# Eight buffers instead of four for the prefix's x in the first gated stage of an attention and feed-forward layer

## The chip, the cores and the metric

The kernel runs on the 8 cores of one Trainium2 chip, all with the same program and different data. The metric is the device time in microseconds of the slowest core, the median of several executions; lower is better. The cores exchange nothing: a pair of cores shares a sequence of the batch, and each core of the pair works out by itself what it needs of the sequence's first half.

## The reference

The input x is (4, 4096, 1024), f32. It is layer-normalised once, and two branches are added to it: a "phase memory" branch with cumulative sums along the sequence, and a gated feed-forward branch.

```python
xn = _layernorm(x)
x  = x + attn(xn, ...) + ffn(xn, ...)

# attn
magnitude = sigmoid(xn @ W_mag.T + b_mag) * 5.0
phi = random_phases * position * 0.01
mem_r = cumsum(magnitude * xn * cos(phi), axis=1)      # along the sequence
mem_i = cumsum(magnitude * xn * sin(phi), axis=1)
acc_mag = cumsum(magnitude, axis=1)
# retrieval with phi + xn @ W_q.T + b_q, layer norm of the 4096 wide context,
# then W1 (2048) with gelu, W2 (1024), and xn is added
# ffn
h = silu((xn @ w1.T) * s1) * ((xn @ w2.T) * s2)        # 4096 wide, the gated stage
h = gelu((h @ h1.T) * s); h = gelu((h @ h2.T) * s)
return (h @ w3.T) * s3
```

## The kernel before

Each core owns 2048 positions (half a sequence). Features lie on the 128 partitions, positions on the free axis in chunks of C = 512. The feed-forward branch runs in two passes (`ps`) of M = 1024 positions, and each pass goes through the stages gated (F), H1, H2, W3, W1, W2. The cumulative sums also need totals over the first half of the sequence, the "prefix": its four chunks of 512 positions are numbered n = 2 to 5 (n = 0, 1 are the core's own chunks of pass 0). Their x comes from HBM as `xp_fm`, in pieces of 128 features x 512 positions f32, 256 KB each, b = 0 to 7 per chunk.

The prefix work is threaded into pass 0 by block. In the first gated stage a block t is one m of `fseq` with both halves h: two half-blocks (i = 2t, 2t + 1), each of 16 matmuls for the gate and the value. Every block takes one slot of weights (`wst`, four slots, filled by POOL's queue, a slot free again when its block is done). ScalarE makes the silu of each half-block and VectorE the product (L1370), which goes to hA, the stage's output; TensorE may start the gate matmuls of half-block i when product i - 3 is done, and the value matmuls when silu i - 2 is done.

Each piece of a prefix chunk is used twice, each time freshly loaded:

- "st" (statistics): VectorE casts it (L1022), ScalarE squares it (L797), and TensorE sums both with a matmul against ones (L587, L589), one block later. The table `CAST_AT` places these: chunk 2 in blocks 3 to 10, chunk 3 in blocks 14 to 21, one piece a block; chunks 4 and 5 in blocks 32 to 35 and 40 to 43, two a block.
- "bd" (build): VectorE normalises it in place and writes the bf16 result (L1085, L1087). `BUILD_AT` places these: chunk 2 in blocks 13 to 16 and chunk 3 in blocks 24 to 27, two pieces a block; chunks 4 and 5 in blocks 38, 39, 46, 47, four a block.

From block 17 on every other block also has a side group of eight matmuls (L579) on the built pieces. The list `xq` holds all 64 uses in their order; in the stretch from block 13 it runs: two builds in 13; two builds and one statistics piece each in 14, 15 and 16; one statistics piece each in 17 to 21. Use i goes to place i % 4 of four places in hB (f32 columns 16 to 19 times C), and its load waits until use i - 4 is over.

SP's queue issues the loads of x and, between them, the stores of the residual (`resd`, 16 of them, L402; VectorE makes residual e in block e + 2). SP works strictly in order: a load that waits holds back all that is behind it. Ahead of the loop it issues vecs, the core's own x (eight loads), positions, and the loads of blocks 0 to 3. In the loop over t it first calls `x_for(t + 4)`, then stores residual t - 2. The place of the residuals in hB is overwritten by the first Gelu of H1, in block 32, where ScalarE waits for all 16 stores.

Of the kernel before, what the change touches and what calls it, by code (L numbers as in the profile page):

```python
# [17 lines left out]
C = 512  # L18
# [34 lines left out]
def casts_of(tile):  # L53

    for n, (t0, per) in CAST_AT.items():
        if t0 <= tile < t0 + 8 // per:
            return [(n, (tile - t0) * per + i) for i in range(per)]
    return []
# [9 lines left out]
def builds_of(tile):  # L68
    for n, (t0, per) in BUILD_AT.items():
        if t0 <= tile < t0 + 8 // per:  # L70
            return [(n, (tile - t0) * per + i) for i in range(per)]
    return []
# [76 lines left out]
def build_program():  # L149
# [53 lines left out]
    hAf = hA.bitcast(F32)  # L203
    hBf = hB.bitcast(F32)
# [5 lines left out]
    def sem(name):  # L210
        return es.enter_context(nc.semaphore(name))
# [1 line left out]

    ld_vec, ld_pos = sem("ld_vec"), sem("ld_pos")
    ld_x0 = [sem(f"ld_x0_{i}") for i in range(8)]
    ld_xr = [sem(f"ld_xr{i}") for i in range(4)]
    ld_xq = [sem(f"ld_xq{i}") for i in range(3)]
    ld_w = [sem(f"ld_w{i}") for i in range(4)]
    ld_ws = [sem(f"ld_ws{i}") for i in range(2)]
# [26 lines left out]
    n = 0  # L246
# [12 lines left out]
    xq = []  # L259
    for t in range(48):  # L260
        for nb in builds_of(t):
            xq.append(("bd",) + nb)
        for nb in casts_of(t):
            xq.append(("st",) + nb)
    xq_at = {what: i for i, what in enumerate(xq)}
    xq2 = []
    for n in (6, 7):
        xq2 += [("st", n, b) for b in range(8)] + [("bd", n, b) for b in range(8)]
# [2 lines left out]
    def xb_done(n, b):  # L271

        if n == 1:
            return a_xb, b + 1
        return v_xb, (b + 1 if n == 0 else (n - 1) * 8 + b + 1)

    def x_in(kind, n, b):

        if n < 2:
            e = n * 8 + b  # L280
            return hBf[:, e * C:(e + 1) * C], ld_x0[e // 2], 16
        if n < 6:
            i = xq_at[kind, n, b]
            o = (16 + i % 4) * C
            return hBf[:, o:o + C], ld_xr[i % 4], 16 * (i // 4 + 1)
        i = xq2_at[kind, n, b]
        return (P, K, Y)[i % 3][:, :], ld_xq[i % 3], 16 * (i // 3 + 1)


    def ap3(tensor, off, dims):  # L290
        return bass.AP(tensor, off, [list(d) for d in dims])

    def x_rows(nm, chunk, b, count):

        return ap3(dr[nm], chunk * 128 * 8 * C + b * C, [[8 * C, 128], [1, count * C]])
# [66 lines left out]
    def _(sync):  # L362
# [4 lines left out]

        def load_xr(kind, n, b):
            i = xq_at[kind, n, b]
            if i >= 4:  # L370
                k4, n4, b4 = xq[i - 4]
                if k4 == "st":
                    sync.wait_ge(*xb_done(n4, b4))
                    sync.wait_ge(a_xsq, n4 * 8 + b4 + 1)
                else:
                    sync.wait_ge(v_xn, n4 * 8 + b4 + 1)
            buf, s, _v = x_in(kind, n, b)
            sync.dma_start(out=buf, in_=x_rows("xp_fm", n - 2, b, 1)
                           ).then_inc(s, 16)

        def load_pos(src, off):
            sync.dma_start(out=POS[:], in_=ap3(dr[src], off, [[T, 128], [1, C]])).then_inc(ld_pos, 16)

        def x_for(t):
            if t in (33, 41):
                i = (t - 25) // 8
                sync.wait_ge(v_y, 8 * i)
                load_pos("pos_p", i * C)
            for nb in builds_of(t):
                load_xr("bd", *nb)  # L390
            for nb in casts_of(t):
                load_xr("st", *nb)

        load_pos("pos_p", 0)
        for t in range(4):
            x_for(t)
        for t in range(32):
            x_for(t + 4)
            e = t - 2
            if 0 <= e < 16:  # L400
                sync.wait_ge(v_res, e + 1)
                sync.dma_start(out=ap3(dr["resd"], (e % 8) * 128 * T + (e // 8) * C, [[T, 128], [1, C]]),  # L402
                               in_=hBf[:, e * C:(e + 1) * C]).then_inc(st_res, 16)
# [8 lines left out]
        for ps in range(2):  # L412
# [37 lines left out]
            def load_xq(i):  # L450
                kind, n, b = xq2[i]
                buf, s, _v = x_in(kind, n, b)
                sync.dma_start(out=buf, in_=x_rows("x_fm", n - 4, b, 1)).then_inc(s, 16)
# [315 lines left out]
    def _(scalar):  # L769
# [9 lines left out]
        def ln1_square(kind, n, b):  # L779
            e = n * 8 + b  # L780
            buf, s, v = x_in(kind, n, b)
            scalar.wait_ge(s, v)
            if n >= 4:
                if e == 32:
                    scalar.wait_ge(mm_ln1, 32)
                elif e == 48:
                    scalar.wait_ge(v_s2, 16)
                if n > 4 or b >= 3:
                    scalar.wait_ge(v_sqa, 7 * (n - 4) + max(b - 2, 0))
                scalar.activation(out=sq_slot(b) if b else S2, in_=buf, func=AF.Square).then_inc(a_xsq, 1)  # L790
                return
            if e >= 3:
                scalar.wait_ge(mm_ln1, e - 2)
            xb, sq = pair(e)
            if n == 1:
                scalar.activation(out=xb, in_=buf, func=AF.Copy).then_inc(a_xb, 1)
            scalar.activation(out=sq, in_=buf, func=AF.Square).then_inc(a_xsq, 1)  # L797
# [739 lines left out]
```

## Time and profile before

| | us |
|---|---|
| median of 3 runs | 3213.96 (3213.21 to 3393.26) |
| the profiled execution | 3212.34 |
| its span on the slowest core (core 3) | 3210.8 |
| spans of all cores | 3204.8 to 3210.8 |
| TensorE busy on core 3 | 3179.3 (99%) |
| VectorE, ScalarE, POOL busy | 1207.7, 855.1, 314.4 |

The span runs from the first to the last instruction of a core; the execution's own time is 1.5 us longer. Shares are of the span. "Granted clock" is the share of TensorE's full clock that the chip allowed. In the views, L and a number is a line of the kernel; PE is TensorE, PEld its weight loads, DVE VectorE, ACT ScalarE, POOL GpSimd, SPq SP's queue. The time in square brackets behind an instruction is how long its engine stood idle just before it and what ended that.

### The profile page before, as it was taken

The numbers are of one execution on the slowest core, as the hardware profiler recorded it, in microseconds if no ns is written. First come the engines' busy times: TensorE is split into PE (matmuls) and PEld (weight loads), VectorE is DVE, ScalarE is ACT, GpSimd is POOL, SyncE is SP. The second block draws the span as 40 slices with busy tenths as digits, with TensorE's granted clock in tenths as the row PEclk, the third lists the DMA queues.
The fourth block names the chain that finished last, engine by engine and source line by source line (L and its number), as shares of the span: only waits on it lengthen the run. The fifth ranks groups of instructions, "written<-read, shape, count | busy, mean of one in ns | idle before, by whom it ended". The sixth has DMA issues, their size and how long they took to land.

```text
span 3210.8 us, 40054 instructions; the slowest of 8 cores (3204.8 to 3210.8 us)
## 1 busy us (share of the span) xinstructions
PE 3179.3 (99%) x14672; PEld 1436.6 (45%) x14672; DVE 1207.7 (38%) x2148; ACT 855.1 (27%) x1261; POOL 314.4 (10%) x596
## 2 busy tenths in 40 slices
PE   7999999999999999999999999999999999999999
PEld 2444444444444444444444444444444444444444
DVE  5564545236565640633226665664000000044001
ACT  3233544334444331012204434443100000000000
POOL 1111101001101100000011110110000000000000
PEclk9999999999999999999999999999999999999999
DMA  6876665556666665987675666666444444498444
GB/s 138 136 145 113 120 128 100 87 94 102 103 106 98 106 110 96 233 174 144 129 141 92 100 96 103 102 103 105 78 74 78 76 75 79 74 207 197 74 79 105
DMA packets 141023, 361.35 MB, mean 113 GB/s; under 512 B 13600, under 2 KB 30112, under 8 KB 140832
## 3 DMA queue, kind: packets, MB, share of 16 engines
q0 software_dynamic: 85248, 251.70, 50.3%
q1 hardware_dynamic: 47136, 90.32, 11.0%
q10 hardware_dynamic: 8448, 16.78, 1.7%
q8 instruction: 121, 1.98, 0.3%
q14 instruction: 70, 0.57, 0.1%
HBM read 568.46 MB, written 41.94 MB: 190 GB/s over the span
## 4 chain that ended last, share of the span: by engine, by line
PE 97%; DMA 1%; DVE 1%; issue 1%; ACT 0%; DVEq 0%; SPq 0%; ACTq 0%
PE ps L692 55%; PE ps L740 14%; PE ps L659 12%; PE ps L721 7%; PE ps L579 5%; PE ps L763 3%; DMA hB<-xp_fm 1%; DMA hB<-x_fm 0%; PE ps L587 0%; PE ps L589 0%; ACT hB L898 0%; DVE tY L1072 0%; DVE tRA L1072 0%; DVE tRB L1072 0%; DVE hA L1370 0%
## 5 line engine op out<-in xcount | busy, mean ns | idle before, releaser
L692 PE MATMUL ps<-hA,wst 128*128 128x512 bf16 x4096 | 892.9, 379 | 0.0
L692 PE MATMUL ps<-hB,wst 128*128 128x512 bf16 x4096 | 888.5, 379 | 0.0
L692 PEld LDWEIGHTS ps<-hB,wst 128*128 128x128 bf16 x4096 | 400.8, 98 | 483.3
L692 PEld LDWEIGHTS ps<-hA,wst 128*128 128x128 bf16 x4096 | 400.8, 98 | 483.3
L659 PE MATMUL ps<-xnt,wst 128*128 128x512 bf16 x2048 | 452.9, 381 | 11.9 <-DVE xnt L1074 6.5
L740 PE MATMUL ps<-hB,wst 128*128 128x512 bf16 x2048 | 442.7, 379 | 0.0
L659 PEld LDWEIGHTS ps<-xnt,wst 128*128 128x128 bf16 x2048 | 200.8, 98 | 257.9 <-issue 20.7
L740 PEld LDWEIGHTS ps<-hB,wst 128*128 128x128 bf16 x2048 | 200.4, 98 | 241.6
L519 POOL DMA_DIRECT2D wst<-h_t x256 | 135.3, 528 | 1635.7 <-PE ps L692 1582.2
L1452 DVE SCALAR_TENSOR_TENSOR alt<-ps,vec,alt 128x512 f32<-128x512 f32 x32 | 22.6, 746 | 683.5 <-PE ps L721 678.6
L943 ACT ACTIVATE hA<-ps,vec 128x512 bf16<-128x512 f32 x128 | 81.0, 684 | 690.4 <-PE ps L692 690.4
L943 ACT ACTIVATE hB<-ps,vec 128x512 bf16<-128x512 f32 x128 | 81.0, 684 | 541.8 <-PE ps L692 541.8
L721 PE MATMUL ps<-hA,wst 128*128 128x512 bf16 x1024 | 221.3, 379 | 0.0
L776 ACT ACT_TABLE_LOAD x157 | 201.4, 1283 | 7.1 <-DVE hbm L1013 4.3
L986 ACT ACTIVATE hA<-ps,vec 128x512 bf16<-128x512 f32 x64 | 40.5, 683 | 544.0 <-PE ps L740 544.0
L1370 DVE SCALAR_TENSOR_TENSOR hA<-ps,vec,hB 128x512 bf16<-128x512 f32 x128 | 95.8, 749 | 173.9 <-PE ps L659 131.8
L898 ACT ACTIVATE hB<-ps,vec 128x512 f32<-128x512 f32 x128 | 86.8, 683 | 273.1 <-PE ps L659 272.0
L721 PEld LDWEIGHTS ps<-hA,wst 128*128 128x128 bf16 x1024 | 100.2, 98 | 120.8
L1467 DVE TENSOR_TENSOR hA<-ps,hA 128x512 f32<-128x512 f32 x32 | 20.7, 686 | 315.5 <-PE ps L763 315.5
L519 POOL DMA_DIRECT2D wst<-w_t x112 | 59.1, 528 | 715.3 <-PE ps L740 400.0
L579 PE MATMUL ps<-xnt,wsd 128*128 128x512 bf16 x512 | 121.0, 379 | 0.0
L763 PE MATMUL ps<-hA,wst 128*128 128x512 bf16 x512 | 110.8, 379 | 0.0
(175 smaller groups left out, 1897.7 us busy)
## 6 DMA issues: line engine op xcount, KB each, us to landing
wst<-h_t POOLq DMA_DIRECT2D x256, 512.0 KB, 5.2
wst<-w_t POOLq DMA_DIRECT2D x112, 512.0 KB, 6.0
wst<-fw_t POOLq DMA_DIRECT2D x128, 256.0 KB, 5.4
hB<-xp_fm SPq DMA_DIRECT2D x64, 256.0 KB, 6.5
wsd<-wmag_t POOLq DMA_DIRECT2D x64, 256.0 KB, 6.4
ctxd<-alt SPq DMA_DIRECT2D x32, 512.0 KB, 6.8
hB<-ctxd ACTq DMA_DIRECT2D x16, 1024.0 KB, 40.1
wsd<-wq_t POOLq DMA_DIRECT2D x32, 256.0 KB, 5.3
```

What stands on the lines that cost most here:

```text
L519: gpsimd.dma_start(out=wst[:, s * 2048:(s + 1) * 2048], in_=ap3(wd, m * 128 * IN + half * 2048, [[IN, 128], [1, 2048]])).then_inc(ld_w[s], 16)
L579: ins = tensor.matmul(psum[bank][:, :], wsd[:, o:o + 128], mov(k), start=(k == 0), stop=(k == 7))
L659: ins = tensor.matmul(psum[bank][:, :], wst[:, o:o + 128], xn(k, h), start=(k == 0), stop=(k == 7))
L692: ins = tensor.matmul(psum[2 * p + h][:, :], wst[:, o + kk * 128:o + kk * 128 + 128], src, start=(k == 0), stop=(k == 31))
L721: ins = tensor.matmul(psum[2 * p + h][:, :], wst[:, o + kk * 128:o + kk * 128 + 128], cA(k, h), start=(k == 0), stop=(k == 31))
L740: ins = tensor.matmul(psum[2 * p + h][:, :], wst[:, o + kk * 128:o + kk * 128 + 128], cB(k, h), start=(k == 0), stop=(k == 31))
L763: ins = tensor.matmul(psum[2 * p + h][:, :], wst[:, o + k * 128:o + k * 128 + 128], cA(16 + k, h), start=(k == 0), stop=(k == 15))
L776: scalar.preload_act_table_set(name)
L898: scalar.activation(out=silu_slot(i), in_=psum[FBANK[2 * i % 5]][:, :], func=AF.Silu, scale=col("s1", m)).then_inc(a_silu, 1)
L943: scalar.activation(out=cB(m, h) if t < 32 else cA(m, h), in_=psum[2 * p + h][:, :], func=AF.Gelu, scale=col("h1s" if t < 32 else "h2s", m ...
L986: scalar.activation(out=cA(16 + m, h), in_=psum[2 * p + h][:, :], func=AF.Gelu, bias=col("b1", m), scale=1.0).then_inc(a_gel, 1)
L1370: vector.scalar_tensor_tensor(out=cA(m, h), in0=psum[FBANK[(2 * i + 1) % 5]][:, :], scalar=col("s2", m), in1=silu_slot(i), op0=ALU.mult, o ...
```

## The change

The list of uses and the blocks in which they fall stay as they are. For chunks 2 and 3 (`n < 4`) the uses go round eight places: the four in hB and four in hA at the f32 columns 28 to 31 times C, which are the places of the gated stage's output for m = 28 to 31, written in blocks 28 to 31. For chunks 4 and 5 the four places in hB are used as before. Each place has a semaphore of its own; `xq_prior` names the use that last had the place, and the load waits for that one. SP asks for the loads of blocks 0 to 7 ahead of the loop and for those of block t + 8 in step t, still ahead of the store of residual t - 2.

```diff
-    ld_xr = [sem(f"ld_xr{i}") for i in range(4)]
+    ld_xr = [sem(f"ld_xr{i}") for i in range(8)]
...
+    xq_slot, xq_round, xq_prior = [], [], []
+    for i, (_kind, n, _b) in enumerate(xq):
+        slot = i % 8 if n < 4 else i % 4
+        past = [e for e in range(i) if xq_slot[e] == slot]
+        xq_slot.append(slot)
+        xq_round.append(len(past) + 1)
+        xq_prior.append(past[-1] if past else None)
...
             i = xq_at[kind, n, b]
-            o = (16 + i % 4) * C
-            return hBf[:, o:o + C], ld_xr[i % 4], 16 * (i // 4 + 1)
+            slot = xq_slot[i]
+            if slot < 4:
+                return hBf[:, (16 + slot) * C:(17 + slot) * C], ld_xr[slot], 16 * xq_round[i]
+            return hAf[:, (24 + slot) * C:(25 + slot) * C], ld_xr[slot], 16 * xq_round[i]
...
             i = xq_at[kind, n, b]
-            if i >= 4:
-                k4, n4, b4 = xq[i - 4]
+            if xq_prior[i] is not None:
+                k4, n4, b4 = xq[xq_prior[i]]
...
         load_pos("pos_p", 0)
-        for t in range(4):
+        for t in range(8):
             x_for(t)
         for t in range(32):
-            x_for(t + 4)
+            if t < 28:
+                x_for(t + 8)
             e = t - 2
```

## Rows read from the trace of the kernel before

**Rows 1.** Cores view: span of each core and mean granted clock.
```profile
core 0: 3206.7 us, clock 0.998
core 1: 3205.4 us, clock 0.998
core 2: 3206.9 us, clock 0.998
core 3: 3210.8 us, clock 0.997
...
core 5: 3210.3 us, clock 0.998
...
core 7: 3209.0 us, clock 0.998
```

**Rows 2.** Waits of ScalarE, 120 to 180 us: total, times, longest.
```profile
ACT sqs L797 <- DMA hB<-xp_fm: 28.3, 4, 10.1
```

**Rows 3.** Chain that ended last, 0 to 290 us: start, duration, what.
```profile
140.14 10.63 DMA hB<-xp_fm
...
163.15 6.92 DMA hB<-xp_fm
```

**Rows 4.** Timeline of TensorE, core 3: start, duration, instruction.
```profile
124.26 26.06 PE L659 MATMUL ps<-xnt,wst 128*128 128x512 bf16 x120
...
171.56 3.52 PE L659 MATMUL ps<-xnt,wst 128*128 128x512 bf16 x8 [2.23 <-ACT hB L898]
...
177.07 5.13 PE L659 MATMUL ps<-xnt,wst 128*128 128x512 bf16 x23
```

**Rows 5.** Timeline of SP's queue: a group of three loads.
```profile
110.74 29.72 SPq L378 DMA_DIRECT2D hB<-xp_fm  x3
```

**Rows 6.** Chain that ended last, later pieces: undisturbed TensorE work.
```profile
176.80 0.21 PE ps L587
...
224.29 1.73 PE ps L579 x8
226.01 13.81 PE ps L659 x64
```

**Rows 7.** Windows of core 3: us, busy PE, PEld, DVE, ACT, POOL, clock, DMA share, GB/s.
```profile
72.90:124.20 51.30, 51.30 (x239) 23.28 (x238) 27.30 (x43) 12.73 (x20) 7.38 (x14) 1.00 0.96 152
...
166.50:180.00 13.50, 11.27 (x46) 4.60 (x44) 8.96 (x16) 3.77 (x7) 1.74 (x3) 0.87 1.04 209
```

**Rows 8.** Timeline of TensorE, core 0, same two places as rows 4.
```profile
124.95 26.06 PE L659 MATMUL ps<-xnt,wst 128*128 128x512 bf16 x117
...
172.91 7.07 PE L659 MATMUL ps<-xnt,wst 128*128 128x512 bf16 x31
```

**Rows 9.** Window 124 to 180 us of cores 2, 5 and 7, in that order.
```profile
124.00:180.00 56.00, 51.94 (x238) 22.76 (x237) 37.52 (x59) 16.27 (x25) 9.01 (x17) 1.00 0.85 159
...
124.00:180.00 56.00, 49.24 (x226) 21.49 (x225) 36.26 (x58) 14.70 (x22) 9.02 (x17) 1.00 0.78 150
...
124.00:180.00 56.00, 50.34 (x224) 21.84 (x223) 36.92 (x58) 15.02 (x23) 8.43 (x16) 0.97 0.81 153
```

**Rows 10.** Source view of L537 (weight loads on POOL's queue), 70 to 180 us.
```profile
L537 POOL DMA_DIRECT2D wst<-fw_t x28: 527/534/547, 73.2 to 176.1; - x28
DMA to landing us min/median/max: 5.0/8.3/12.6
```

**Rows 11.** The start: landings of L537 in 0 to 60 us; timeline rows.
```profile
DMA to landing us min/median/max: 5.8/12.4/19.2
...
31.41 13.33 PE L659 MATMUL ps<-xnt,wst 128*128 128x512 bf16 x61 [1.02 <-DVE xnt L1074]
...
47.49 0.75 DVE L1370 SCALAR_TENSOR_TENSOR hA<-ps,vec,hB 128x512 bf16<-128x512 f32 x1
```

**Rows 12.** Timeline of VectorE: gate products one block apart.
```profile
154.61 0.75 DVE L1370 SCALAR_TENSOR_TENSOR hA<-ps,vec,hB 128x512 bf16<-128x512 f32 x1
...
160.93 0.75 DVE L1370 SCALAR_TENSOR_TENSOR hA<-ps,vec,hB 128x512 bf16<-128x512 f32 x1 [1.92 <-ACT hB L898]
...
163.32 0.75 DVE L1370 SCALAR_TENSOR_TENSOR hA<-ps,vec,hB 128x512 bf16<-128x512 f32 x1
```

## The prediction

> **What bounds the kernel now.** I read the page first: the matrix engine is busy in nearly the whole span and makes up 97% of the chain that ended last, so only time in which it stands still can be won. The cores view comes next, since the time is that of the slowest core: 3210.8 us on core 3, but 3204.8 to 3206.9 us on five others [rows 1]. Then the waits of the first 290 us. ScalarE waited four times, 28.3 us in all, for a piece of the prefix's x [rows 2]. In the chain the same place shows the load itself: asked for at 140.14 us and landed 10.63 us later, and again at 163.15 us [rows 3]. Last, TensorE's timeline: one stretch runs from 124.26 us (block 12 of the gated stage; a block is one m, both halves) to 177.07 us (block 18) [rows 4].
>
> How the wait reaches TensorE: `xq` lists the prefix's x in order of use. Blocks 3 to 10 take one piece each, but blocks 14 to 16 take three each (two to be normalised, one for chunk 3's statistics). With four places, piece i may be asked for only when piece i-4 is used up. Piece 12, needed by ScalarE in block 14, waits for piece 8, which VectorE normalises in block 13. So SP, which issued a load at 110.74 us, is held inside that group of loads until 140 us [rows 5], and the piece lands 10 us after ScalarE wants it. ScalarE works in order, so its next silu is late, and the matmuls two half-blocks on wait for the silu.
>
> **What the wait costs.** In the stretch TensorE has 6 blocks of 32 matmuls. 64 of them take 13.81 us, so 192 take 41.43; one side group of eight takes 1.73; three pairs of statistics matmuls at 0.21 or 0.22 each take 1.29 [rows 6]. That is 44.45 us. The stretch lasts 177.07 - 124.26 = 52.81 us: 8.36 us are lost. About 1.8 of them are eight matmuls at 3.52 us instead of 1.73 right after the third wait; in the windows view the granted clock of the 13.5 us there is 0.87, the rest at 1.00, so these ran at the lower of TensorE's two levels, 1.2 for 2.4 GHz, after 2.23 us of idleness [rows 4, 7]. They go with the wait.
>
> The same subtraction on core 0: it passes from 124.95 to 172.91, 47.96 us, a loss of 3.51 [rows 8]. Cores 2, 5 and 7 show TensorE idle for 56 - 51.94 = 4.06, 6.76 and 5.66 us between 124 and 180 us [rows 9]; it counts neither the half-speed matmuls nor the modelled ends of matmuls, so it reads a loss low. Core 1 spans 3205.4 us, and cores 4 and 6 no more.
>
> **The change, part by part.** (1) Eight places instead of four for chunks 2 and 3. Piece 12 now waits for piece 4, used in block 7; piece 15 for piece 7 (block 10). Both are asked for before 120 us and land by 135 us even with the 12.6 us of the slowest landing in rows 10. Piece 18 (block 16) waits for piece 10, the first one normalised in block 14, at about 146.4 us; with 12 us it lands at 158.4. Without stalls block 16 starts at 124.26 + 4 x 6.91 + 0.43 = 152.3 and its first silu ends at 154.9, so ScalarE waits 3.5 us here; but the silu behind that wait is first needed by TensorE in the middle of block 17, at 164.8. Cost 0, with 5 us to spare.
>
> (2) SP is one queue. `x_for(t + 8)` stands ahead of the store of residual t - 2, so at t = 8 SP is held on piece 8 until block 13, and stores 6 to 11 are issued behind pieces 16 to 23 in blocks 14 and 15. Nobody waits for these stores before the first Gelu stage, where ScalarE overwrites their place at about 280 us. Price 0, except as traffic: from 140 to about 175 us SP issues pieces 16 to 27 and stores 6 to 15, 22 transfers of 256 KB, where it now issues 12 pieces and 8 stores between 140.14 and 180 us.
>
> (3) Do the later pieces come in time behind those stores? The busy stretch from 72.9 to 124.2 us moved 152 GB/s at a DMA share of 0.96 [rows 7]: 1.7 us a piece, 3.5 us if the weights on POOL's queue take every second turn. From 146.4 us on, in SP's order: piece 18, store, 19, store, 20, store, 21, store, 22, store, 23. At 3.5 us each piece 20 lands at about 164 to 167 (wanted by ScalarE in block 18, at 171), 21 at about 174 (wanted at 178), 22 at 181 (187), 23 at 188 (195). Each has some 4 us of room, and TensorE another 5 behind it. Cost 0; bound above: if each transfer took 4.5 us, piece 21 would come some 3 us late and TensorE's room would still take that, so I put 0 to 4 us.
>
> (4) Four more loads at the start: pieces 4 to 7 go out right behind pieces 0 to 3 instead of after 60 us. They share the DMA engines with the first eight weight loads, whose landings reach 19.2 us [rows 11]. The last of those is issued at 16.2 and lands at 35.5 us; it is needed by the half-block that starts 41 matmuls into the run of 61 at 31.41, so at 31.41 + 41 x 13.33/61 = 40.4. That half-block ends at 43.8, and VectorE, busy building xnt, takes up its product only at 47.49 [rows 11]: 3.7 us more. Four pieces at 1.7 us delay by at most 7 us, inside 4.9 + 3.7 = 8.6. Cost 0, bound 0 to 2. The freed later slots (blocks 7 to 10) relieve 72 to 124 us, where TensorE waits for nothing: gain 0.
>
> (5) Is there another bound right under the wait? VectorE in blocks 15 to 16: from one gate product at 154.61 to the one a block later at 163.32 is 8.71 us, of which 1.92 is the wait for the late silu [rows 12]: 6.79 us of its own against 7.34 us (6.91 + 0.43) for TensorE's block. It keeps up, barely. In block 13 it is 2 us late by the rows of chunk 2, and TensorE has two half-blocks (6.9 us) of room. Cost 0 to 1.
>
> (6) From block 32 on the slots are again `i % 4`, each waiting for the same or an earlier use; the places in hA are empty by block 27 and written from block 28. Cost 0.
>
> On DMA sharing, the row first: the 28 weight loads of 70 to 180 us landed after 5.0 to 12.6 us although SP's queue was full for much of it [rows 10]. The Trainium skill, "DMA: Bandwidth & Descriptors", section "Queues, rings and completion order", says that each engine takes turns between the queues it has work for, packet by packet; by that rule the weights keep their turn and the sum stays as it is, and the trace agrees.
>
> **Sum.** Core by core, span less loss: core 0 3206.7 - 3.5 = 3203.2; core 3 3202.4; core 5 at most 3203.5, core 7 at most 3203.3, core 2 at most 3202.8; core 1 falls under 3203.2 once it loses 2.2, less than any loss read. The slowest core goes from 3210.8 to about 3203.2: 7.6 us. The profiled execution lasted 3212.34 us; it would be 3204.7. The runs' median is 3213.96, 1.6 above it: 3206.4 us. All behind block 18 is TensorE without a gap, so nothing gives the gain back.
>
> **Rivals.** (A) The wait returns in smaller form, in blocks 16 to 20 (point 3) or through VectorE (point 5): half of the gain stays, about 3210. For it: VectorE's margin of 0.55 us a block, landings of 10 to 12 us. Against it: the 5 us of room behind ScalarE. (B) Not the load but something beneath it holds TensorE, and nothing is won: 3214. Against it: the chain names the load three times, and outside this stretch no such gap is seen. (C) The other side, slower: SP's 22 transfers hold back the weights. A weight pair is issued three blocks, 22 us, ahead. It decides from a landing over 22 us on. If they all went first, 22 x 1.7 = 38 us plus 5.0 make 43, so TensorE would stand 21 us: 3206.4 + 21 = 3227. Against it: with 20 such transfers the worst landing now is 12.6 us. The same page of the Trainium skill, section "Back-pressure in remote DMA", says for transfers between cores that stalled writes stall the other queues of a DMA engine too; if local stores did the same it would be this case, and no row shows that.
>
> **How the numbers follow.** Forecast 0.80 (3204.5 to 3208.5), A 0.11, B 0.05, C 0.04. The range reaches down 3 us for a slowest core that drops further (upper bound of the loss, 8.4, and 2 us of scatter) and up into A: 3203.5 to 3211. Two per cent, about what a measurement of this kernel can tell from no change, is 64 us, and no case reaches it on either side: within 2% 0.98, 0.01 each for the others.
>
> **What would show it.** Right: ScalarE's wait for the prefix's x in blocks 14 to 17 falls from 28.3 to under 6 us; TensorE runs from block 12 to block 18 in 44.5 us on all cores, at clock 1.00; SP issues no load between about 118 and 140 us and a burst of loads and stores from 140 on; spans of the cores draw together at 3200 to 3203.5. Wrong: a wait of TensorE for weights or a clock under 1 in 140 to 200 us (C), a ScalarE wait for x over 8 us in blocks 16 to 20 (A), the stretch still 48 us or more (B), or the first block-4 matmul later than 72.9 us (point 4).

## The result and the profile after

The changed kernel takes 3205.07 us in the median of 12 runs, the lowest 3204.12 us, against a lowest of 3211.53 us for the kernel before. The ratio of the two is 0.9975, with a 95% interval of 0.9965 to 0.9984: 0.25% faster, or 8.0 us (5 to 11) of 3212. The forecast of 3206.4 against 3213.96 is a ratio of 0.9976. Some executions of either kernel are disturbed and take 3360 to 3880 us, so that the plain median of all 12 runs before is 3303.61 us; all comparisons here are of undisturbed runs.

The cores view of the kernel after, columns as in [rows 1]:

```profile
core 0: 3202.4 us, clock 0.999
core 1: 3202.8 us, clock 0.998
core 2: 3203.7 us, clock 0.998
core 3: 3201.3 us, clock 0.998
...
core 5: 3200.4 us, clock 0.998
...
core 7: 3201.4 us, clock 0.999
```

Core 3 fell from 3210.8 to 3201.3 us and core 5 from 3210.3 to 3200.4, while core 0 gained 4.3 and core 2, with 3.2, is now the slowest. The rows below are of core 2. First the chain that ended last, from 120 us on (start, duration, what):

```profile
125.57 0.22 PE ps L600
125.78 3.67 PE ps L670 x17
129.45 0.05 issue
129.50 10.74 PE ps L670 x49
140.24 0.05 issue
140.29 10.74 PE ps L670 x49
...
153.84 6.91 PE ps L670 x32
...
168.09 1.73 PE ps L590 x8
169.81 0.22 PE ps L598
170.03 0.21 PE ps L600
170.24 2.38 PE ps L670 x11
```

No load stands in it any more, where [rows 3] had two of 10.63 and 6.92 us; "issue" is time for which the profile shows no wait. From the first gate matmul of block 12 (125.78) to that of block 18 (170.24) are 44.46 us; in [rows 4] it was 52.81. This subtraction, made on TensorE's timeline of every core, gives what a stretch loses over the 44.46 us of pure work:

| loss in us | core 0 | 1 | 2 | 3 | 4 | 5 | 6 | 7 | mean |
|---|---|---|---|---|---|---|---|---|---|
| before | 3.5 | 4.6 | 5.0 | 8.4 | 4.2 | 7.7 | 4.6 | 7.9 | 5.7 |
| after | 0 | 0 | 0 | 0 | 0 | 0 | 0 | 0 | 0 |

The mean of the eight spans falls by 5.3 us, from 3207.4 to 3202.2: the loss of this stretch and little else.

ScalarE's timeline, again of core 2, shows the four squares (pieces 12, 15, 18 and 19) that had waited 28.3 us on core 3 before [rows 2]:

```profile
142.06 0.62 ACT L808 ACTIVATE sqs<-hA 128x512 bf16<-128x512 f32 x1
...
148.97 0.62 ACT L808 ACTIVATE sqs<-hA 128x512 bf16<-128x512 f32 x1
...
156.51 0.63 ACT L808 ACTIVATE sqs<-hB 128x512 bf16<-128x512 f32 x1
...
163.64 0.62 ACT L808 ACTIVATE sqs<-hB 128x512 bf16<-128x512 f32 x1
```

None has a wait in brackets. On cores 0, 1, 6 and 7 the third of them, of piece 18, still waits, 1.7 to 2.5 us, and TensorE loses nothing by it. SP's queue (columns as in [rows 5]) is idle until the first build of block 13 and then busy:

```profile
104.76 15.00 SPq L388 DMA_DIRECT2D hA<-xp_fm  x3
119.86 0.38 SPq L413 DMA_DIRECT2D resd<-hB  x1
141.50 6.69 SPq L388 DMA_DIRECT2D hB<-xp_fm  x3
148.28 0.39 SPq L413 DMA_DIRECT2D resd<-hB  x1
...
159.44 2.51 SPq L413 DMA_DIRECT2D resd<-hB  x3
162.04 2.29 SPq L388 DMA_DIRECT2D hB<-xp_fm  x2
```

### The profile page after: what moved, and what is told of

It reads as the page before. It is cut to its first block, busy times and chain, and to the rows that moved or that the text cites. A ratio compares the mean times of both kernels' runs of the same rounds, so it can differ in the third digit from the quotient of the medians.

```text
span 3203.7 us, 39757 instructions; the slowest of 8 cores (3200.4 to 3203.7 us)
## 1 busy us (share of the span) xinstructions
PE 3161.3 (99%) x14379; PEld 1436.7 (45%) x14672; DVE 1208.9 (38%) x2148; ACT 856.4 (27%) x1261; POOL 315.6 (10%) x596
## 4 chain that ended last, share of the span: by engine, by line
PE 98%; issue 1%; DVE 1%; DMA 0%; ACT 0%; DVEq 0%; SPq 0%; ACTq 0%
PE ps L703 55%; PE ps L751 14%; PE ps L670 13%; PE ps L732 7%; PE ps L590 5%; PE ps L774 3%; DMA hB<-x_fm 0%; PE ps L598 0%; PE ps L600 0%; DVE tY L1083 0%; DVE tRA L1083 0%; DVE tRB L1083 0%; DVE hA L1381 0%; DVE xnt L1085 0%; DVE hA L1478 0%
## 5 line engine op out<-in xcount | busy, mean ns | idle before, releaser
L1463 DVE SCALAR_TENSOR_TENSOR alt<-ps,vec,alt 128x512 f32<-128x512 f32 x32 | 22.6, 747 | 683.5 <-PE ps L732 678.0
L1381 DVE SCALAR_TENSOR_TENSOR hA<-ps,vec,hB 128x512 bf16<-128x512 f32 x128 | 95.9, 750 | 165.4 <-PE ps L670 134.0
```

Of the source, the lines that this page charges most:

```text
L1381: vector.scalar_tensor_tensor(out=cA(m, h), in0=psum[FBANK[(2 * i + 1) % 5]][:, :], scalar=col("s2", m), in1=silu_slot(i), op0=ALU.mult, o ...
```

## The experiments

The number of places and the distance of the request are separate parts of the change, so the first two kernels undo one each.

**Eight places, four blocks ahead.**

```diff
-        for t in range(8):
+        for t in range(4):
             x_for(t)
         for t in range(32):
-            if t < 28:
-                x_for(t + 8)
+            x_for(t + 4)
```

> Eight places for chunks 2 and 3 as in the changed kernel, but SP asks only four blocks ahead as before. Theory (the number of places releases the loads early enough): piece 12 then waits for piece 4, used in block 7, and SP reaches it in its step 10, so it lands some 15 us before it is wanted; the stretch from block 12 to block 18 lasts 44.5 us on every core and the time is that of the changed kernel, about 3205. Rival (the earlier requests are what counts): the stretch keeps 48 to 53 us and the time stays near 3213.

The ratio to the kernel before is 0.9972 (0.996 to 0.9985); spans are 3200.6 to 3203.2 us, and the stretch loses 0 on all eight cores.

**Four places, eight blocks ahead.**

```diff
-        slot = i % 8 if n < 4 else i % 4
+        slot = i % 4
```

> Four places as before, but SP asks eight blocks ahead. Theory: every load still waits for the piece four before it, so piece 12 is again asked for at about 140 us and the loss of 3.5 to 8.4 us per core stays: about 3213, or 1 to 2 us more because eleven residual stores are now held back into the same stretch. Rival (asking early is what counts): 3205.

The profiled execution takes 3212.24 us, a second one 3216.71, both among the times of the kernel before that were taken beside them (3212.25 to 3237.93). The stretch loses 5.6, 3.4, 3.9, 4.0, 7.5, 4.1, 5.9 and 8.6 us, 5.4 in the mean, as in the kernel before (5.7). ScalarE's waits in 120 to 200 us name the same load:

```profile
ACT sqs L808 <- DMA hB<-xp_fm: 31.5, 4, 10.7
```

So the number of places gives the whole gain; asking eight blocks ahead adds nothing to it, and the stores held back cost nothing that this run shows.

**Six places.** The line above with `i % 6 if n < 4`.

> Six places instead of eight, the rest as in the changed kernel. Piece 12 waits for piece 6 (block 9) and lands in time; piece 15 waits for piece 9, normalised at about 142 us, so it lands at about 150 to 152, some 3 us after ScalarE wants it; piece 18 waits for piece 12 (cast at about 149), lands near 158 to 160. Theory (TensorE has about 5 us of room behind a late piece): ScalarE waits 3 to 8 us in all, the stretch still takes 44.5 us, 3205. Rival (no room: each us that ScalarE waits is a us of TensorE): 48 us or more, 3208 to 3210.

The loss is 0 on all cores and the spans are 3200.6 to 3203.3 us; the four runs compared took 3204.8 to 3206.3, and their ratio is 0.9959 (0.9927 to 0.9991). ScalarE does wait on core 4, as its timeline shows:

```profile
153.70 0.63 ACT L808 ACTIVATE sqs<-hB 128x512 bf16<-128x512 f32 x1 [5.70 <-DMA hB<-xp_fm]
154.24 1.25 ACT L909 ACTIVATE hB<-ps,vec 128x512 f32<-128x512 f32 x2
161.48 0.63 ACT L808 ACTIVATE sqs<-hB 128x512 bf16<-128x512 f32 x1 [6.00 <-DMA hB<-xp_fm]
162.02 1.25 ACT L909 ACTIVATE hB<-ps,vec 128x512 f32<-128x512 f32 x2
166.99 0.63 ACT L808 ACTIVATE sqs<-hB 128x512 bf16<-128x512 f32 x1 [3.72 <-DMA hB<-xp_fm]
```

15.4 us of waiting for loads cost TensorE nothing. A wait of ScalarE is not yet a loss: the silu behind it is needed only later.

**Five places.** The same with `i % 5`.

> Five places, the rest as in the changed kernel. Piece 12 waits for piece 7 (block 10): in time. Piece 15 waits for piece 10, normalised at about 147 us, and lands 9 to 10 us after ScalarE wants it at 148; piece 18 waits for piece 13, normalised at about 153, and lands 8 to 12 us after it is wanted. Theory (about 6 us of each such wait are covered before TensorE stands): a loss of 2 to 6 us in the stretch, 3207 to 3210. Rival (with six places nothing is lost because three early pieces are enough): 44.5 us, 3205.

The loss is 0.8, 0, 2.4, 1.2, 2.4, 1.8, 2.1 and 2.5 us, 1.6 in the mean; the one execution compared takes 3207.29 us. On core 4, ScalarE and then TensorE:

```profile
158.49 0.63 ACT L808 ACTIVATE sqs<-hB 128x512 bf16<-128x512 f32 x1 [9.96 <-DMA hB<-xp_fm]
```

```profile
159.84 1.89 PE L670 MATMUL ps<-xnt,wst 128*128 128x512 bf16 x8 [1.36 <-ACT hB L909]
```

A wait of 9.96 us became 1.36: 8.6 us of it were covered. The other cores agree: longest waits of 8.8 to 10.1 us of ScalarE became 0.2 to 1.5 us, and those of 6.1 and 8.3 us (cores 1 and 0) none. A further 0.6 or 0.7 us on seven cores is a statistics matmul that waits for VectorE's cast of a piece. Four, five and six places lose 5.7, 1.6 and 0 us in the mean.

**Four places, the square later.** The kernel before, but ScalarE squares the piece after the second silu of the block.

```diff
-                    if i % 2 == 0:
+                    if i % 2:
                         for nb in casts_of(t):
                             ln1_square("st", *nb)
-                    else:
```

> The kernel before with four places and unchanged loads; only ScalarE's square of a statistics piece stands behind the silu of the block's second half-block instead of the first. Theory (TensorE stands because the late load holds ScalarE's next silu, and nothing else needs the piece so early): the load of piece 12 still lands at about 151 us, ScalarE still waits for it, but the silu now behind it is needed only at about 154, so the stretch takes 44.5 to 46 us and the time is 3205 to 3208. Rival (VectorE's cast, or the matmuls of the statistics, are held by the same loads and would stop TensorE by themselves): VectorE waits for the piece instead and the stretch keeps at least half of its loss, 3209 to 3213.

The loss is 1.7, 1.0, 0, 3.0, 5.4, 0.7, 4.6 and 1.6 us, 2.3 in the mean. The ratio of the times, 0.999 (0.9975 to 1.0005), does not tell this kernel from the one before: six of the seven runs compared took 3207.36 to 3210.08 us, under the lowest of the kernel before beside them (3212.25), and the seventh 3225.77. The losses, of one execution, are clearer. Five cores lose more behind the stretch, where TensorE waits 0.3 to 1.4 us for a silu in block 19; to the end of block 22 the loss is 2.9 us in the mean, and that of the kernel before is still 5.7. So moving one instruction, without any buffer, takes half of the loss away, which shows that ScalarE's order passed that half on; the other half stays, as the rival had it. On core 6, the timeline:

```profile
162.72 0.63 ACT L797 ACTIVATE sqs<-hB 128x512 bf16<-128x512 f32 x1 [9.51 <-DMA hB<-xp_fm]
162.74 0.43 DVE L1021 CAST sqs<-hB 128x512 bf16<-128x512 f32 x1 [2.46 <-DMA hB<-xp_fm]
...
163.32 0.59 PE L587 MATMUL ps<-sqs,ones_w 128*128 128x512 bf16 x1 [2.99 <-DVE sqs L1021]
```

Here the silu is out of the way and the statistics matmul of the same piece holds TensorE, 2.99 us. The rest of this core's 4.6 us is for the most part slow matmuls: in the window 163 to 168 us the granted clock was 0.67, that is, part of it at the lower level. Core 4, which loses most, shows a third way. Its side group waits for a built piece of VectorE:

```profile
169.75 3.21 PE L579 MATMUL ps<-alt,wsd 128*128 128x512 bf16 x8 [2.07 <-DVE alt L1086]
```

Cores 0 and 3 wait there too, 1.2 and 2.5 us. Beneath ScalarE's order the late loads reach TensorE through VectorE.

**More traffic in the burst.** The changed kernel, with one or three more transfers ahead of each of the pieces 16 to 23.

```diff
+            for _ in range(1 if 16 <= i < 24 else 0):   # 3 in the second kernel
+                j = extra[0]
+                extra[0] += 1
+                sync.dma_start(out=ap3(dr["scr"], j * 128 * M, [[M, 128], [1, M]]),
+                               in_=xnt[:, 0:M]).then_inc(st_extra, 16)
             buf, s, _v = x_in(kind, n, b)
```

> The changed kernel, with one additional 256 KB transfer (a store of constant data from xnt to a scratch tensor) ahead of each of the pieces 16 to 23 on SP's queue: 8 more transfers in the burst of blocks 13 to 16, 30 instead of 22. Theory (1.7 to 2 us a transfer, some 6 us of room behind ScalarE, weights keep their turn): piece 18 lands about 4 us late, piece 23 near 190 where it is wanted at 196; no loss, 3205. Rival (the burst was already at its limit, at 3.5 us a transfer): pieces 21 to 23 come 10 to 20 us late, 3210 to 3220.

With one, the loss is 0 on every core, the one execution compared takes 3203.41 us, its spans are 3200.5 to 3201.8, and ScalarE waits 4.01 us for piece 18 and 2.15 for piece 19, on core 1.

> As the run before with three additional transfers per piece, 24 in all. Theory: the loads of x are what suffers, since they stand in the same queue: pieces 18 to 23 land 9 to 14 us after they are wanted, TensorE waits for ScalarE's silu and loses 6 to 12 us, 3211 to 3217; the weights on POOL's queue still land within 22 us and TensorE never waits for them. Rival (a full SP queue holds back the weights too): TensorE waits for the weight loads as well and the time is 3225 or more.

With three, the only execution takes 3220.26 us, the stretch loses 17.2, 7.9, 15.2, 4.3, 15.5, 7.1, 6.8 and 14.4 us, 11.0 in the mean, more than the 6 to 12 expected on four cores. On those four (0, 2, 4 and 7) it is one wait of TensorE, of 12.5 to 14.6 us, and nothing is lost behind it. On the others ScalarE waits for four or five pieces, and TensorE two or three times, 5.7 us at most, in part behind the stretch: to the end of block 22 cores 1, 3, 5 and 6 lose 8.9, 12.4, 13.0 and 6.8 us, and the mean of all is 12.9. Core 0, the chain, ScalarE, and TensorE:

```profile
147.03 30.22 DMA hB<-xp_fm
```

```profile
177.39 0.63 ACT L818 ACTIVATE sqs<-hB 128x512 bf16<-128x512 f32 x1 [23.24 <-DMA hB<-xp_fm]
182.44 0.63 ACT L818 ACTIVATE sqs<-hB 128x512 bf16<-128x512 f32 x1 [3.27 <-DMA hB<-xp_fm]
190.56 0.62 ACT L818 ACTIVATE sqs<-hA 128x512 bf16<-128x512 f32 x1
```

```profile
178.74 3.57 PE L680 MATMUL ps<-xnt,wst 128*128 128x512 bf16 x8 [14.64 <-ACT hB L919]
```

Piece 18 stands behind nine additional stores and two loads of the same queue, which began at 139.2 us, and lands at 177.3: 38 us for 12 transfers, 3.2 us each, while weights are moving too (on cores 1, 3, 5 and 6 the same 12 took 26 to 29 us, 2.2 to 2.4 each). Of ScalarE's 23.24 us again 8.6 are covered (23.24 - 14.64). After that stop TensorE of core 0 waits for nothing more. The weights on POOL's queue, in the source view of 140 to 215 us:

```profile
L558 POOL DMA_DIRECT2D wst<-fw_t x14: 527/536/742, 144.8 to 209.6; - x14
DMA to landing us min/median/max: 8.3/11.4/17.2
```

17.2 us at worst, here and over all cores, under the 22 us that they have, and TensorE waited for none on any core. The rival with the weights falls even at more than twice the burst, as far as one execution tells.

**A version that beats both.** In the kernel after, all losses are gone in the stretch, and the spans differ by when a core gets through its start: core 2 (3203.7) reaches the second of the two statistics matmuls at the end of block 4 at 74.03 us, core 5 (3200.4) at 70.80. At the start VectorE stands for the first silu, in the timeline of core 2 after:

```profile
34.00 0.69 DVE L1068 SCALAR_TENSOR_TENSOR tTH<-ps,tTH 128x512 f32<-128x512 f32 x1
38.35 0.75 DVE L1381 SCALAR_TENSOR_TENSOR hA<-ps,vec,hB 128x512 bf16<-128x512 f32 x1 [3.66 <-ACT hB L909]
39.02 0.68 DVE L1083 TENSOR_TENSOR tRB<-hB,tA 128x512 f32<-128x512 f32 x1
```

```diff
                 t = i // 2
+                if ps == 0 and i < 4:
+                    for b in range(2 * i, 2 * i + 2):
+                        build_own0(1, b)
                 vector.wait_ge(mm, mm_at["F", ps, m, h, 1])
...
                 if ps == 0:
-                    if i < 4:
-                        for b in range(2 * i, 2 * i + 2):
-                            build_own0(1, b)
```

> The changed kernel, and besides that, in the first four half-blocks, VectorE builds its two pieces of the own chunk 1 before the gate product instead of after it. Theory (what bounds the start is VectorE's chain of builds, which stands 3.7 us for the first silu at 33.5 to 37.1 us): two builds fill that wait, the last one ends 2 to 3 us earlier, the first statistics matmul of block 4 comes at 69 to 71 us instead of 70.8 to 74.0, and the time is 3202 to 3203.5. Rival (the later product holds TensorE, or the start is bound by the x loads): no change, 3205.

Core 7 of this kernel, VectorE's timeline:

```profile
33.60 0.69 DVE L1068 SCALAR_TENSOR_TENSOR tTH<-ps,tTH 128x512 f32<-128x512 f32 x1
36.07 0.69 DVE L1083 TENSOR_TENSOR tRB<-hB,tA 128x512 f32<-128x512 f32 x1 [1.78 <-ACT tTH L816]
...
38.87 0.75 DVE L1384 SCALAR_TENSOR_TENSOR hA<-ps,vec,hB 128x512 bf16<-128x512 f32 x1
```

The idle time falls from 3.66 to 1.78 us and the product finds its silu ready. The last of these builds starts at 51.57 us on core 2 after and at 48.63 here, 17.57 and 15.03 us behind the instruction at 34.00 and 33.60: 2.5 us less, of which the wait is 1.9 and the product that no longer stands ahead of the last two builds about 0.7. The second statistics matmul of block 4 comes at 66.6 to 70.6 us instead of 70.8 to 74.0, 4 us earlier in the mean; the 1.5 us beyond the 2.5 are not explained. The spans are 3196.2 to 3200.2 us. The executions compared took 3199.71, 3201.72 and 3202.60 us, each under the lowest of the changed kernel (3204.12) and under the 3203.41 of the changed kernel with one more transfer a piece, which was timed beside them. The ratio to the kernel before is 0.9966 (0.9944 to 0.9987), an interval that overlaps that of the change alone (0.9965 to 0.9984); that this version is the faster of the two rests on the spans and on those single times.

## Why the prediction came out as it did

The mechanism of the gain and its size came as forecast; what failed is the last step, from the size to what a measurement can tell, and it is taken up at the end of this section. Of the size, 7.6 us were put and 8.0 (5 to 11) measured, 3206.4 us against 3205.07. Core by core it had core 0 at 3203.2 (3202.4), core 3 at 3202.4 (3201.3), core 5 at most 3203.5 (3200.4). It erred on core 2, where "at most 3202.8" met 3203.7, since its start came 1.8 us later in this execution than in the one before (74.03 against 72.20 us for block 4), a scatter which the subtraction took as fixed. That the totals agree to about 1 us is in part luck: the slowest core was another than the sum had, and starts scatter by 3 us between cores.

What the wait costs: shown. The stretch takes 44.46 us on all cores, the half-speed matmuls went with it, and the two kernels that undo one part show that the loss goes with the places. The way to TensorE was put too narrowly. The prediction has only the late silu; TensorE's waits on core 3 before, 120 to 180 us, have a second line, the statistics matmul that waits for VectorE's cast of the late piece:

```profile
PE ps L659 <- ACT hB L898: 4.5, 3, 2.2
PE ps L587 <- DVE sqs L1022: 1.4, 2, 0.7
```

This left the sum as it was, since the places take away both, and it is what the kernel with the late square ran into.

Point 1, pieces 12, 15 and 18: the first two as put. For piece 18 the step forecast a wait of 3.5 us from a landing of 12; on core 2 it landed in 8.5 us and ScalarE did not wait, on four other cores it waited 1.7 to 2.5. The size of the term was off, and it was covered either way.

Point 2, SP as one queue: the gap is there, 119.9 to 141.5 us, and nothing waited for the stores.

Point 3, the later pieces: mis-sized to the safe side. It took 3.5 us a transfer. Piece 21 was issued at 154.6 and landed after 10.8 us, at 165.4 (forecast 174), piece 23 at 177.6 (forecast 188). From the issue of piece 18 at 147.9 these are 7 transfers in 17.5 us and 11 in 29.7, 2.5 to 2.7 us each. 2.2 to 3.2 us is what the queue gave when it was fuller (three additional transfers). The room behind ScalarE was mis-sized too: point 1 has it right, 3.5 us of wait with 5 to spare, 8.5 in all, and the five-place kernel and the one with three additional transfers show 8.6; but point 3 and rival A carried on the 5 that were left over as if they were the whole. Both errors have the same sign, so the burst was further from harm than the prediction said: 8 more transfers cost nothing and 24 cost 12.9 us in the mean.

Point 4, the start: the added loads lengthen the slowest landing of a weight load in the first 60 us by 0.6 to 3.8 us core by core, from 19.2 to 22.6 us before to 23.0 to 24.3 after, inside the 8.6 us allowed; the second statistics matmul of block 4 starts at 72.2 us in the mean of the cores after and 72.0 before.

Point 5, VectorE as the next bound: it kept up in blocks 12 to 17 with no wait of TensorE for it.

On the rivals. A (the wait returns smaller) happened in none of the changed kernel's cores; with five places it happens. B (something beneath the load) is false for the change, since the load's wait itself goes; but of the kernel with the late square it is true of half the loss. C (the weights) did not come even with 24 more transfers. For the taking of turns, [rows 10] tested little, since SP was held for some 30 of their 110 us [rows 5]; the trace has a harder test now: with SP's queue so full that a load took 30.22 us, the weights of POOL's queue landed in 8.3 to 17.2 us. The Trainium skill, "DMA: Bandwidth & Descriptors", section "Queues, rings and completion order", has the engines alternate between the queues, and these rows agree with it. They would also agree with a rule by which POOL's queue simply goes first. Not tried is the part of rival C on stalled writes: none of the runs stalled one on purpose.

The step that failed is in "How the numbers follow": that two per cent, 64 us, is about what a measurement of this kernel can tell from no change, so that the forecast came out as "within 2%" at 0.98. No row stood behind the two per cent, and the same paragraph reckons with 2 us of scatter. The runs show in its place an interval of 0.1% to either side (0.9965 to 0.9984): the six times before lie at 3211.53 to 3213.96 us, the seven after at 3204.12 to 3205.19, with 6 us between them. So the 0.24% that the sum gave was well beyond the noise, a gain that should have been called one; the 0.98 is true of the size and says too little of the sign.

## What to carry to other kernels

Where a ring of buffers feeds uses at an uneven rate, count the places against the densest stretch of the list of uses, not against its mean: four places served one piece a block, and failed at three. How early a load is asked for in the program's text is nothing where its buffer is not free. And read a wait of an in-order engine together with what stands behind it: here 8.6 us of each long one were covered, and moving the waiting instruction behind the next needed one took away half of the loss that four more buffers took away whole, until the other users of the same loads, on VectorE, came to bound it.

## What the runs showed of the hardware that was not expected

Two queues on the same DMA engines behave very differently under one burst. (The DMA view of the kernel after, core 2, 140 to 180 us, gives the packets of the two queues as 54.3 and 40.6% of the time of the same 16 engines.) In the changed kernel SP's ten stores of 140 to 180 us took up to 24.4 us to land and the slowest load 27.4 us, while the weights of the other queue took at most 15.4 us (core 2). With three additional transfers a piece, the cost was uneven over the cores: 14.4 to 17.2 us on cores 0, 2, 4 and 7, and 6.8 to 13.0 us on the others. On the first four, piece 18 came 21.1 to 23.2 us after ScalarE wanted it and later ones at most 3.7; on the others it came after 11.0 to 14.3, and later ones up to 8.6 us late. Why the same queue serves the same list in these two ways is not shown.
